# V first in the pairs with V, Wo's share ahead of E in the others, and x's copy on ScalarE

### Which function is being tuned?

```python
x = x + 0.5 * ffn(layernorm(x))
x = x + attn(layernorm(x))
x = x + 0.5 * ffn(layernorm(x))

def attn(x):                                  # 16 heads of 64
    q, k, v = heads(x @ Wq), heads(x @ Wk), heads(x @ Wv)
    q, k = rope(q), rope(k)
    a = softmax(einsum('bhqd,bhkd->bhqk', q, k) / sqrt(64))
    return merge(einsum('bhqk,bhkd->bhqd', a, v)) @ Wo

def ffn(x):                                   # 8 experts, hidden width 512, one expert for a token
    probs = softmax(x @ Wr + br)
    gate, idx = max(probs), argmax(probs)
    y = relu(x @ W1[idx] + b1[idx]) @ W2[idx] + b2[idx]
    return gate * y
```

### What does the change do?

In the slots with V, TensorE's order after the scores becomes V, first turns of E, Wo's share, Q and K, second turns (before: first turns, V, second turns, Q and K, Wo's share). In the other slots it becomes Wo's share, first turns, Q and K, second turns (before: first turns, Q and K, second turns, Wo's share). ScalarE copies V ahead of the first turns of E. In feed-forward the copy of x to XT moves from VectorE to ScalarE, behind the copy of W1; VectorE keeps the token numbers.

```diff
--- before.py
+++ after.py
@@ -477,6 +477,12 @@
             def expert(r):
                 return act.snap(experts[r % RING], min_val=0, max_val=EXPERTS - 1)
 
+            def copy_x(j, p):
+                act.wait_ge(s.xt_mm, j + 1)
+                if not (isinstance(j, int) and j < 2):
+                    act.wait_ge(s.h_mm, j - 1)
+                act.activation(XT[:, p, :], bank[X_BANK[p]][:, 0:P], ACT.Copy).then_inc(s.xt_out, 1)
+
             def copy_w1(q, r):
 
                 j, p = q * RING + r, r % 2
@@ -499,6 +505,7 @@
             def slot(q, r, w1=True, ahead=True):
                 if w1:
                     copy_w1(q + (r + 2) // RING, (r + 2) % RING)
+                    copy_x(q * RING + r + 2, r % 2)
                 if r % 2 == 1:
                     relu(q, r)
                 if ahead:
@@ -509,8 +516,9 @@
                 act.wait_ge(w1_in, 16)
             for r in range(RING):
                 load_expert(0, r)
-            copy_w1(0, 0)
-            copy_w1(0, 1)
+            for r in range(2):
+                copy_w1(0, r)
+                copy_x(r, r)
             for r in range(RING):
                 slot(0, r)
                 if n == 1 and r == 3:
@@ -760,6 +768,7 @@
                 first = TOKENS[1][1] + 2 * (9, 10, 11, 15).index(j)
                 normalise(dve, s, range(first, first + 2))
             if j == 12:
+                dve.wait_ge(s.xt_out, 15)
                 wide = len(tiles_of(1, 1)) * EXPERTS
                 left = bank[X_BANK[0]][:, P:P + 2 * wide]
                 route_counts(dve, s, 1, 1, left[:, 0:wide], left[:, wide:2 * wide])
@@ -797,14 +806,11 @@
                 if ahead:
                     load_expert(q, r + 1)
 
-            def copy_x(j, r):
+            def take_token(j, r):
+
                 dve.wait_ge(s.xt_mm, j + 1)
-                if not (isinstance(j, int) and j < 2):
-                    dve.wait_ge(s.h_mm, j - 1)
-                dve.tensor_copy(XT[:, r % 2, :], bank[X_BANK[r % 2]][:, 0:P]).then_inc(s.xt_out, 1)
-                if n == 1:
-                    dve.tensor_tensor(token[:, bass.ds(j, 1)], XG[:, r % RING, D:D + 1],
-                                      con[:, bass.ds(C_TOKEN + TILES + j, 1)], ALU.min).then_inc(s.token_set, 1)
+                dve.tensor_tensor(token[:, j:j + 1], XG[:, r % RING, D:D + 1],
+                                  con[:, C_TOKEN + TILES + j:C_TOKEN + TILES + j + 1], ALU.min).then_inc(s.token_set, 1)
 
             def add_b2(j, r, rounds):
 
@@ -819,10 +825,12 @@
                                   ALU.add).then_inc(s.y_out, 1)
 
             load_expert(0, 0)
-            for j in range(2):
-                copy_x(j, j)
+            if n == 1:
+                for j in range(2):
+                    take_token(j, j)
             for j in range(RING):
-                copy_x(j + 2, j + 2)
+                if n == 1:
+                    take_token(j + 2, j + 2)
                 relu(0, j)
                 if j >= 2:
                     add_b2(j - 2, j - 2, None)
@@ -832,8 +840,8 @@
             last = NG // RING - 1
 
             def tile(q, r, ahead=True, more=True):
-                if more:
-                    copy_x(q * RING + r + 2, r + 2)
+                if more and n == 1:
+                    take_token(q * RING + r + 2, r + 2)
                 relu(q, r, ahead)
                 add_b2(q * RING + r - 2, (r - 2) % RING, None if isinstance(q, int) and q == 1 and r < 2
                        else q if r >= 2 else q - 1)
@@ -1041,26 +1049,30 @@
                 pe.wait_ge(xT_lo_set, b + 2)
             if g == LEAD + 2 and not first:
                 pe.wait_ge(wo_added, QT * b)
-            if not (first and g < 1):
+            v = v_slot(g)
+            if v:
+                if not (last and v[0] == 0):
+                    if early(b, g - 1):
+                        pe.wait_ge(ffn[1].rank_out, 1)
+                    pe.wait_ge(rope_w, G + LEAD) if ahead(b, g - 1, last) else None
+                    pe_project_v(pe, v[0], v[1], P_BANK)
                 pe_turn_e(pe, *shifted(b, g, -1), 0)
-            v = v_slot(g)
-            if v and not (last and v[0] == 0):
-                if early(b, g - 1):
-                    pe.wait_ge(ffn[1].rank_out, 1)
-                pe.wait_ge(rope_w, G + LEAD) if ahead(b, g - 1, last) else None
-                pe_project_v(pe, v[0], v[1], P_BANK)
-            if not (first and g < 1) and v:
+                if not (first and g < 4):
+                    pe_wo(pe, *shifted(b, g, -4))
+                if ahead(b, g, last):
+                    pe.wait_ge(v_set, 4 * b + g + 1 if g < PAIRS else 4 * b + g - 1)
+                    pe_project_qk(pe, *shifted(b, g, LEAD))
                 pe_turn_e(pe, *shifted(b, g, -1), 1)
-            if v and ahead(b, g, last):
-                pe.wait_ge(v_set, 4 * b + g + 1 if g < PAIRS else 4 * b + g - 1)
-            elif ahead(b, g, last):
-                pe.wait_ge(rope_w, G + LEAD)
-            if ahead(b, g, last):
-                pe_project_qk(pe, *shifted(b, g, LEAD))
-            if not (first and g < 1) and not v:
-                pe_turn_e(pe, *shifted(b, g, -1), 1)
-            if not (first and g < 4):
-                pe_wo(pe, *shifted(b, g, -4))
+            else:
+                if not (first and g < 4):
+                    pe_wo(pe, *shifted(b, g, -4))
+                if not (first and g < 1):
+                    pe_turn_e(pe, *shifted(b, g, -1), 0)
+                if ahead(b, g, last):
+                    pe.wait_ge(rope_w, G + LEAD)
+                    pe_project_qk(pe, *shifted(b, g, LEAD))
+                if not (first and g < 1):
+                    pe_turn_e(pe, *shifted(b, g, -1), 1)
             if g == LEAD + 1:
                 pe.wait_ge(et_set, HEADS * b + 2 * g)
                 if not first:
@@ -1152,11 +1164,11 @@
                 exps(act, ffn[1], 1, 0)
             if not (first and g < 3):
                 act_ot(act, *shifted(b, g, -3))
-            if not (first and g < 1):
-                act_et(act, *shifted(b, g, -1), 0)
             v = v_slot(g)
             if v and not (last and v[0] == 0):
                 act_v(act, 4 * b + g if g < PAIRS else 4 * b + g - 2, v[0], v[1], P_BANK)
+            if not (first and g < 1):
+                act_et(act, *shifted(b, g, -1), 0)
             act_exp(act, b, g, 0)
             if not (first and g < 1):
                 act_et(act, *shifted(b, g, -1), 1)
```

### What did one profiled run look like?

One profiled execution on the slowest core, in us unless ns is written; L12 is line 12 of the kernel. 1 busy time (PEld: TensorE's weight loads), 2 busy tenths in 40 slices (PEclk: granted clock), 3 DMA queues, 4 the chain that ended last, 5 costly groups with the idle time before them and its releaser, 6 DMA issues.

```text
span 965.1 us, 22935 instructions
## 1 busy us (share of the span) xinstructions
PE 890.8 (92%) x6369; PEld 671.8 (70%) x6370; DVE 690.0 (71%) x1827; ACT 602.1 (62%) x1823; POOL 363.0 (38%) x406
## 2 busy tenths in 40 slices
PE   3759998999999999999999999999999999989994
PEld 3659997666666666666666666666666666569994
DVE  5565685667868778777676767676678888758655
ACT  1226654767676667676766676767667666656562
POOL 0456401863233232332323332323232266614763
PEclk9669998999999999999999999999999999999998
DMA  9823322343321212221212212121212122202326
GB/s 290 285 61 90 98 71 55 91 117 102 82 49 44 55 47 51 49 50 47 52 46 52 52 46 55 44 55 44 53 48 53 45 68 75 69 21 68 87 82 198
DMA packets 79708, 73.44 MB, mean 76 GB/s; under 512 B 13824, under 2 KB 57888, under 8 KB 79648
## 3 DMA queue, kind: packets, MB, share of 16 engines
q1 hardware_dynamic: 75040, 63.30, 24.9%
q0 software_dynamic: 4608, 9.46, 3.2%
HBM read 20.24 MB, written 18.92 MB: 41 GB/s over the span
## 4 chain that ended last, share of the span: by engine, by line
PE 79%; DVE 8%; issue 4%; ACT 3%; POOL 2%; DMA 2%; DVEq 1%; SPq 0%; ACTq 0%; POOLq 0%
PE bank L1001 13%; PE bank L992 13%; PE bank L1019 13%; PE bank L975 8%; PE bank L362 8%; PE bank L378 7%; PE bank L1027 4%; PE bank L981 4%; PE bank L1009 3%; ACT E L1137 2%; PE bank L436 1%; PE bank L339 1%; ACT w_raw L1130 1%; DVE X L729 1%; DVE negmax L1224 1%
## 5 line engine op out<-in xcount | busy, mean ns | idle before, releaser
L1386 POOL TENSOR_TENSOR qk<-qk,w_raw 128x512 f32<-128x512 f32 x128 | 163.8, 1279 | 454.9 <-DMA w_raw<-rot_w 454.6
L1137 ACT ACTIVATE E<-bank,negmax 128x256 f32<-128x256 f32 x512 | 238.6, 479 | 8.5 <-DVE negmax L1224 8.3
L1224 DVE TENSOR_REDUCE negmax<-bank 128x2 f32<-128x512 f32 x256 | 164.2, 683 | 65.8 <-PE bank L992 65.2
L1001 PE MATMUL bank<-con,E 128*128 128x128 f32 x1024 | 164.4, 283 | 13.0 <-ACT ET L1130 1.6
L1001 PEld LDWEIGHTS bank<-con,E 128*128 128x128 f32 x1024 | 107.2, 140 | 92.5 <-issue 92.1
L1217 DVE TENSOR_TENSOR qk<-bank,con 128x512 f32<-128x512 f32 x128 | 87.9, 687 | 83.2 <-PE bank L975 83.1
L992 PE MATMUL bank<-qk 64*128 64x256 f32 x1024 | 146.1, 404 | 1.4 <-POOL qk L1386 1.4
L992 PEld LDWEIGHTS bank<-qk 64*128 64x128 f32 x1024 | 88.5, 187 | 55.9 <-issue 37.3
L1130 ACT ACTIVATE ET<-bank 128x512 f32<-128x512 f32 x128 | 76.7, 599 | 77.8 <-PE bank L1001 77.7
L1130 ACT ACTIVATE w_raw<-bank 128x512 f32<-128x512 f32 x128 | 76.8, 600 | 76.8 <-PE bank L1001 75.3
L486 ACT ACTIVATE W_tile<-W 128x512 f32 x96 | 60.2, 629 | 83.3 <-PE bank L362 72.3
(11 more groups left out here) (124 smaller groups left out, 1438.3 us busy)
## 6 DMA issues: line engine op xcount, KB each, us to landing
w_raw<-rot_w SPq DMA_DIRECT2D x512, 64.0 KB, 2.0
grouped_x<-blank SPq DMA_DIRECT2D x12, 258.0 KB, 3.4
XG<-grouped_x SPq DMA_DIRECT2D x48, 64.5 KB
XG<-grouped_x SPq DMA_DIRECT2D x48, 64.0 KB, 1.9
grouped_y<-Y SPq DMA_DIRECT2D x48, 64.0 KB, 1.5
X<-in_x SPq DMA_DIRECT2D x4, 512.0 KB, 7.3
W<-in_w SPq DMA_DIRECT2D x1, 2048.0 KB, 14.8
XN<-results SPq DMA_DIRECT2D x8, 256.0 KB, 4.3
```

The source lines that it names most:

```text
L1001: mm = pe.transpose(bank[T_BANK][:, kt * SEQ + t * P:kt * SEQ + (t + 1) * P], E[:, g % 2, x, t, kt * P:(kt + 1) * P], ident)
L1137: ins = act.activation(E[:, p, x, t, :], bank[2 * p + x][:, t * SEQ:(t + 1) * SEQ], ACT.Exp, bias=negmax[:, p, x, t:t + 1], accum_out=tota ...
L1224: dve.tensor_reduce(negmax[:, p, x, :], bank[2 * p + x][:, :].rearrange("p (t s) -> p t s", t=QT), AX.X, ALU.max, negate=True).then_inc(ma ...
L1386: pool.tensor_tensor(pair, pair, w_raw[:, g % 2, :], ALU.add).then_inc(qk_set, 1)
```

### How long did it take before?

| stretch, us | TensorE busy | VectorE | ScalarE | granted clock |
|---|---|---|---|---|
| whole span, 965.1 | 890.8 (92%) | 690.0 (71%) | 602.1 (62%) | 0.973 |
| 90 to 165, feed-forward, 75.0 | 70.87 | 50.99 | 41.70 | 0.98 |
| 400 to 500, attention, 100.0 | 97.63 | 71.89 | 69.39 | 1.00 |
| 600 to 700, attention, 100.0 | 97.87 | 69.26 | 68.88 | 1.00 |
| 850 to 940, feed-forward, 90.0 | 86.87 | 62.62 | 53.12 | 0.98 |

### Faster or slower?

The kernel now needs 1.8% less time.

The kernel after the change takes 949.98 us (949.41 to 952.02, 4 runs) against 967.32 us before (966.81 to 968.0, 4 runs). The ratio is 0.9824, 95% interval 0.9807 to 0.9841: 17.3 us faster, where 948 us was forecast. The profiled execution of after was the longest of its four runs, at 952.02 us with a span of 950.2 us, so the two spans differ by 14.9 us, a little less than the medians.

The account below looks back on a forecast made before the run. TensorE was taken to bound the attention stage, with only short waits between its matmul groups left to win. The terms 23 − 6 + 2 = 19 us took 967 to 948 us, range 940 to 958.

Parts of the forecast that it names:

- The two waits in a slot with V: Pairs with V: waits of 0.25 us before E's second turns and 0.14 before Q and K; closing them gains 23 us.
- Slot 4: Pair 4: without Wo's share there, idle before Wo's back turns grows by about 0.43 us in 15 batches, 6 us lost.
- The other reorderings: Attention, Wo's share moved ahead of E in the remaining pairs without V: worth 0 to 3 us.
- Feed-forward: Moving x's copy to ScalarE gives at most 2 us, as TensorE is busy for 70.87 of 75 us there.
- The strongest way to the other side: Attention: ScalarE brings V and E late, no wait closes, pair 4 still loses 6 us, and the time is 973 us.

### Why was the prediction right, and where some of its steps were not?

The forecast was 948 us, in a range of 940 to 958; the kernel took 949.98 us, from 967.32 before. The main cause is that TensorE now does E's first turns and Wo's share, 0.85 us of work, in the time that ScalarE needs to copy V, in the slots that also project V (2, 3, 6 and 7 of the eight of a batch, one slot for a pair of heads). With the new order of these slots alone the kernel took 945.6 us beside 968.1 for the kernel before, 22.5 us less, and the slots with V fell from 5.67 to 5.29 us; in the whole change, too.

**The two waits in a slot with V: the size was right, the reason in part wrong.** The step was to read waits from distances between starts, 0.25 us ahead of the second turns of E (the exponentials) and 0.14 ahead of Q and K, and to fill both with work that needs neither copy. It priced them at 0.37 us for a pair; the slots with V lost 0.38. Over the 56 of them in batches 1 to 14 that is 21.1 us; the six others, which the forecast of 23 us counted too, lie in the first and the last batch, and neither of these two got shorter as a whole. The step also held that E's first turns and Wo's share just fill the 0.85 us from V's last matmul to the end of its copy (by the rows, from 0.23 us behind the start of that matmul to the start of Q and K). Here is that stretch in the timeline of TensorE of the kernel after, in slot 7 (start us, us, engine, line, operation):

```profile
410.62 0.39 PE L989 MATMUL bank<-w_hi,xT_lo 128*128 128x512 f32 x1
410.85 0.60 PE L1009 MATMUL bank<-con,E 128*128 128x128 f32 x4
411.28 0.60 PE L1035 MATMUL bank<-shared,Wo 128*128 128x256 f32 x2
411.70 0.39 PE L983 MATMUL bank<-xT_hi,w_hi 128*128 128x256 f32 x1
```

From the start of E's turns to Q and K pass 0.85 us, all filled. With Wo's share taken out of that place and put last in these slots, the same 0.85 us passed with 0.25 shown as idle behind V's copy, the slot rose to 5.73 us, and the kernel took 975.39 us. So V's and E's new order is not enough by itself.

What failed in this step is why V's copy came when it did: it was said to be queued behind E's. In the timeline of ScalarE of the kernel before, E's copy had ended by then, at 453.79:

```profile
453.19 0.60 ACT L1130 ACTIVATE w_raw<-bank 128x512 f32<-128x512 f32 x1 [1.26 <-PE bank L1001]
```

V's copy starts at 453.89, 0.43 us behind the start of V's last matmul (453.46), and 0.43 us in the kernel after as well (405.32 to 405.75), where ScalarE had been idle for 1.41 us. From V's last matmul to Q and K pass 1.08 us in both kernels (453.46 to 454.54, 410.62 to 411.70). The change did not make this way shorter; it put 0.85 us of work into it, where E's second turns alone had filled 0.46 at most. By these rows the two waits of before lay in one and the same stretch, and the wait ahead of E's second turns cost nothing of its own: Q and K would have waited for V's copy all the same. With Wo's share last, E's second turns came behind Q and K without a wait, and the slot was no shorter than before. Wo's share ahead of Q and K with V and E in their old order was not run, so what V's earlier place gives is not measured apart.

The Trainium skill, page "Perfetto Trace Analysis", section "Optimization Strategy", says that the same gap repeating on the engine that should be saturated can mean too little room in PSUM or SBUF; here V shares one bank with Q and K, and both turns of E share another, and with Wo's share last the weight loads of Q and K waited for V's copy for 30.2 us in 62 times, against 14.0 in 62 in the whole change. More room was not tried; other work in the gap closed it without any.

**Slot 4: right.** The step was that Wo's share, moved ahead of E in the slots without V, leaves the back turns of Wo in slot 4 (the turns of the finished sum) with nothing to fill their wait: 0.43 us in 15 batches, 6 us. The waits of TensorE in the kernel after (waited for: us in total, times, longest) show it; before they had 3.9 us in 15 times:

```profile
PE bank L1042 <- ACT w_raw L1142: 10.4, 15, 0.7
```

That is 6.5 us more, 0.43 in a batch. Slot 4 rose by a little more, from 5.63 to 6.11 us, by as much as the other slots without V lost.

**The other reorderings: wrong in sign.** The step put the move of Wo's share in slots 0, 1 and 5 at 0 to 3 us gained. They lost 0.04 to 0.05 us each, 1.9 us over 14 batches. Right behind the scores, Wo's two matmuls take 0.53 us (393.87 to 394.40), where behind E's turns they took 0.43 (449.68 to 450.11 in the trace of before); E's first turns, now behind Wo, take 0.36 for 0.41. ScalarE's copy that Wo's share needs was in time, as forecast: in slot 4 it ends at 393.73, and Wo's share starts at 393.87. With this move alone the kernel took 977.33 us against 968.1, so it costs 9.2 us in all, of which the forecast had 6.

**Feed-forward: the bound was probably too tight.** At most 2 us were allowed for x's copy on ScalarE, as TensorE was busy for 70.87 of 75 us there. Alone it won 2.95 us (965.15 for 968.1); the interval, 1.7 to 3.8, does not exclude 2. The steady tile stayed at 1.90 us; what the step left out are the ends. The first tile starts 1.42 us sooner, where VectorE had a 1.22 us sum in its queue ahead of the copy, and in the profiled executions the part before attention's first scores is 0.85 us shorter and the part behind its last scores 0.87. Where the latter comes from was not found, and about 1.2 us of the 2.95 shows in neither.

**The strongest way to the other side did not come.** It was that ScalarE brings V and E late in its new order, and that the kernel ends at 973 us. V's copy started 0.20 us after E's turns had started, and Q and K followed 0.05 us behind its end.

The three parts alone give -22.5, +9.2 and -2.95: together -16.2 us, against -17.3 for the whole. So they add up within the noise, and the change holds one part that only costs. That the forecast came within 2 us is in part luck: the slots with V gave less than its 23 us, the move of Wo's share took more than its 6, and x's copy seems to have given more than its 2. The slots with V together with x's copy, without the move of Wo's share, was not run.

### What carries over to other kernels?

An engine that shows as 97% busy may still wait 0.14 to 0.25 us at a hand-over, as TensorE did here; distances between starts show it, and the modelled busy time hides it. For each copy that the next step must wait for, count from where the producer's last matmul lets the next one start to the consumer's first (0.85 us here), and put at least that much independent work between them. Two waits inside one such stretch belong together: with the first alone closed, as with Wo's share last, the second grew and the slot was no shorter. Before moving such work, look at what it fills where it stands now: Wo's share filled a wait in slot 4, and that wait came back.

### What did the runs show that was not expected?

The same two matmuls of Wo's share cost 0.53 us behind the scores and 0.43 us behind E's turns. The waits of the weight loads in the kernel after have a large group on this line (waited for: us in total, times, longest; "issue" is time in which nothing that the profile shows was waited for):

```profile
PEld bank L1035 <- issue: 21.3, 64, 0.4
```

That is 0.33 us ahead of the load, 64 times. It does not belong to Wo's share: in the kernel before, E's first turns stood right behind the scores, and their weight load started as late (timeline of the weight loads):

```profile
452.50 0.42 PEld L1001 LDWEIGHTS bank<-con,E 128*128 128x128 f32 x4 [0.33 <-issue]
```

In the kernel after, V's first weight load waits 0.33 us as well (20.2 us in 61 times). So this gap stands behind the scores whatever comes next. None of the runs tells what it is, nor why Wo's share takes 0.10 us longer there.
